# Graph kernel, stage 1: four gather buffers, composition lookup moved ahead, products over two PSUM banks

### What does this kernel compute?

```python
# stage 1: relational layer with attention
x, y = h[src], h[dst]
c = w_comp[etype]                                   # 16 coefficients per edge
msg = einsum('eb,ebo->eo', c, einsum('ei,bio->ebo', x, weight))
a = tanh(relu(sum((x @ A1_w.T + A1_b) * (y @ A2_w.T + A2_b + rel_emb[etype]), -1) / sqrt(32)))
nei = segment_sum(a[:, None] * msg, dst)
curr = h[src[last_edge_of_each_node]] @ self_loop_weight
x = layernorm(x + relu(where(in_deg > 0, nei + curr, 0)))
# stage 2: weighted Laplacian
x = layernorm(x + segment_sum(w[:, None] * (x[dst] - x[src]), src))
```

### What does the change do?

There are four `gx` buffers and four `gathered` semaphores in place of two; the slot helper unrolls its loop four groups at a time and peels four groups at each end. A gather of group t now waits for group t-4 to have been turned. The composition lookup is its own function and stands on TensorE directly behind the first `repeat_comp` of a slot; the copy of its result stands ahead of the copy of the turned features on ScalarE. The products `z` are made two PSUM banks at a time, with two semaphore counts per group in place of four.

```diff
-        gx = [sb(f"gx{i}", [P, STREAMS, SRCW]) for i in range(2)]
+        gx = [sb(f"gx{i}", [P, STREAMS, SRCW]) for i in range(4)]
-        gathered = [sem(f"gathered{i}") for i in range(2)]
+        gathered = [sem(f"gathered{i}") for i in range(4)]
@@ slots
-            peeled(range(first, 6))
-            whole = GROUPS - 2 * (-(-ahead // 2))
-            with eng.Fori(3, whole // 2) as i:
-                for b in range(2):
-                    slot(at(2 * i + b, i, b), lambda k: True)
-            peeled(range(whole, last))
+            peeled(range(first, 4))
+            with eng.Fori(1, GROUPS // 4 - 1) as i:
+                for u in range(4):
+                    slot(at(4 * i + u, i, u), lambda k: True)
+            peeled(range(GROUPS - 4, last))
@@ GpSimd
-                need(po, p1_ready, t - 1)
+                need(po, p1_ready, t - 3)
-                gather0(t, t % 2)
+                gather0(t, t % 4)
@@ TensorE, repeat_comp
+                need(pe, z_ready, 2 * (t - 1) + h + 1)
                 for k in (2 * h, 2 * h + 1):
-                    need(pe, z_ready, KT * (t - 1) + k + 1)
-                    te.matmul(rep_ps[:, k, :], rep[:, k * P:(k + 1) * P], compT[b][:, :], start=True, stop=True
-                              ).then_inc(rep_ready, 1)
+                    m = te.matmul(rep_ps[:, k, :], rep[:, k * P:(k + 1) * P], compT[b][:, :], start=True, stop=True)
+                m.then_inc(rep_ready, 1)
@@ TensorE, look_up in two functions; slot
-            def look_up(t, b, half):
-                pe.wait_ge(type_hot_ready, t + 1)
+            def look_up_rel(t, b, half):
                 ...
                 m.then_inc(rel_ready, 1)
+
+            def look_up_comp(t, b, half):
+                pe.wait_ge(type_hot_ready, t + 1)
                 need(pe, comp_copied, t)
                 ...
                 if has(0):
                     repeat_comp(*it(0), 0)
+                if has(1):
+                    look_up_comp(*it(1))
+                if has(0):
                     sum_score(*it(0))
                 ...
-                    look_up(*it(1))
+                    look_up_rel(*it(1))
@@ ScalarE
-                need(act, comp_ready, t - 1)
+                need(act, rel_ready, t - 1)
                 ...
                 if has(1):
+                    copy_comp(*it(1))
                     copy_xs(*it(1))
                 if has(2):
                     type_one_hot(*it(2))
-                if has(1):
-                    copy_comp(*it(1))
@@ VectorE
-            def times_x(t, b, half, k):
-                ve.wait_ge(rep_ready, KT * t + (k + 1))
-                if k == 0:
+            def times_x(t, b, half, h):
+                ve.wait_ge(rep_ready, 2 * t + (h + 1))
+                if h == 0:
                     ve.wait_ge(xs_copied, t + 1)
                     need(ve, msg_ready, t - 1)
-                v.tensor_tensor(z[b][:, k, :], rep_ps[:, k, :], xsT[b][:, :], ALU.mult).then_inc(z_ready, 1)
+                ks = slice(2 * h, 2 * h + 2)
+                v.tensor_tensor(z[b][:, ks, :], rep_ps[:, ks, :],
+                                xsT[b][:, :].unsqueeze(1).to_broadcast([P, 2, STREAMS * P]), ALU.mult).then_inc(z_ready, 1)
@@ slot
                     times_x(*it(0), 0)
-                    times_x(*it(0), 1)
                 if has(-1):
                     weigh(*it(-1))
                 if has(0):
-                    times_x(*it(0), 2)
+                    times_x(*it(0), 1)
                 if has(-1):
                     add_up(*it(-1), isinstance(it(-1)[0], int) and it(-1)[0] == 0)
-                if has(0):
-                    times_x(*it(0), 3)
```

More of the change, by code:

```diff
@@ L417, in pairs, with slots, at, there @@
                     step(2 * i + b, b)
[L419 to L424, removed]
+        def slots(eng, slot, first, last):
+            def at(t, i, u):
+                def there(k, n=2):
+                    return t + k, (u + k) % n, i * (4 // n) + (u + k) // n
                 return there
@@ L428, in peeled @@
                 for t in ts:
-                    slot(at(t, t // 2, t % 2), lambda k: 0 <= t + k < GROUPS)
-            peeled(range(first, 6))
-            whole = GROUPS - 2 * (-(-ahead // 2))
-            with eng.Fori(3, whole // 2) as i:
-                for b in range(2):
-                    slot(at(2 * i + b, i, b), lambda k: True)
-            peeled(range(whole, last))
+                    slot(at(t, t // 4, t % 4), lambda k: 0 <= t + k < GROUPS)
+            peeled(range(first, 4))
[3 more added lines that the diff above has]
+            peeled(range(GROUPS - 4, last))
         sides = []
@@ L539, in slot @@
                     store_sums(*it(-2))
-            slots(sp, slot, -3, GROUPS + 2, ahead=3)
+            slots(sp, slot, -3, GROUPS + 2)
             for b in range(2):
@@ L774, in messages @@
             def messages(t, b, half, scored):
-                pe.wait_ge(z_ready, KT * (t + 1))
+                pe.wait_ge(z_ready, 2 * (t + 1))
                 if scored:
@@ L784, in messages, with turn_x @@
                 m.then_inc(msg_ready, 1)
-            def turn_x(t, b, half):
-                pe.wait_ge(gathered[b], (half + 1) * (16 * STREAMS))
+            def turn_x(t, b, quarter):
+                pe.wait_ge(gathered[b], (quarter + 1) * (16 * STREAMS))
                 need(pe, xs_copied, t)
@@ L791, in turn_x, with turn_p1 @@
                 m.then_inc(xs_ready, 1)
-            def turn_p1(t, b, half):
+            def turn_p1(t, b, quarter):
                 need(pe, prod_ready, t)
@@ L824, in slot @@
                     repeat_comp(*it(0), 0)
+                if has(1):
+                    look_up_comp(*it(1))
+                if has(0):
                     sum_score(*it(0))
                 if has(1):
-                    turn_x(*it(1))
+                    turn_x(*it(1, 4))
                 if has(-1):
@@ L832, in slot @@
                 if has(1):
-                    turn_p1(*it(1))
+                    turn_p1(*it(1, 4))
                     turn_fill(*it(1))
-                    look_up(*it(1))
+                    look_up_rel(*it(1))
                 if has(-2):
@@ L918, in copy_comp @@
                 act.wait_ge(comp_ready, t + 1)
-                need(act, rep_ready, KT * (t - 1))
+                need(act, rep_ready, 2 * (t - 1))
                 sc.activation(compT[b][:, :], comp_ps[0:3 * NB, :], ACT.Copy).then_inc(comp_copied, 1)
@@ L923, in copy_xs @@
                 act.wait_ge(xs_ready, t + 1)
-                need(act, z_ready, KT * (t - 1))
+                need(act, z_ready, 2 * (t - 1))
                 sc.activation(xsT[b][:, :], xs_ps[:, :], ACT.Copy).then_inc(xs_copied, 1)
```

### What does the profiler show before the change?

The page is one execution under the profiler, slowest core; times in us unless marked ns, Lnnn a source line. Parts: engine busy times, 40 slices in busy tenths (PEclk is TensorE's granted clock), DMA queues, the critical chain, the costliest instruction groups (busy, mean ns, idle before and its releaser), DMA issues.

```text
span 1565.7 us, 34678 instructions
## 1 busy us (share of the span) xinstructions
PE 1194.0 (76%) x11240; PEld 720.4 (46%) x11241; DVE 1046.7 (67%) x2640; ACT 835.7 (53%) x1482; POOL 949.2 (61%) x968
## 2 busy tenths in 40 slices
PE   1599906889888989888888700688888879888885
PEld 0233303444444455444444300466666656666664
DVE  9547733776666676666767634677777777777776
ACT  1445603555444444444544200677777777777874
POOL 5000065676556666656666676777777777777772
PEclk9999999998778888878988555899999999999998
DMA  2701053555444455445445411111111111111110
GB/s 59 231 11 32 1 104 73 100 104 94 88 76 87 89 89 90 88 84 92 95 90 91 103 21 22 12 13 13 12 13 13 13 12 13 13 13 12 13 13 15
DMA packets 214119, 86.55 MB, mean 55 GB/s; under 512 B 188357, under 2 KB 204712, under 8 KB 213961
## 3 DMA queue, kind: packets, MB, share of 16 engines
q0 software_dynamic: 36912, 45.90, 17.3%
q1 hardware_dynamic: 176887, 39.90, 12.8%
q10 hardware_dynamic: 290, 0.41, 0.1%
HBM read 67.01 MB, written 19.13 MB: 55 GB/s over the span
## 4 chain that ended last, share of the span: by engine, by line
POOL 36%; PE 35%; issue 14%; DMA 6%; DVE 5%; ACT 3%; SPq 0%; POOLq 0%; DVEq 0%
POOL gx L664 27%; PE ps L782 8%; PE ps L766 7%; DMA gx<-src_tab,sidx 5%; PE ps L790 4%; POOL gx L635 3%; ACT compT L920 3%; PE ps L699 2%; PE ps L772 2%; PE ps L796 2%; POOL arena L650 2%; POOL fill_tab L624 2%; PE ps L811 2%; POOL arena L655 1%; PE ps L710 1%
## 5 line engine op out<-in xcount | busy, mean ns | idle before, releaser
L852 PE MATMUL ps<-arena 128*128 128x272 bf16 (+2 forms) x3744 | 477.2, 286 | 180.4 <-DVE arena L1323 180.3
L635 POOL DMA_INDIRECT gx<-src_tab,sidx x416 | 396.9, 954 | 237.6 <-PE ps L796 132.4
L664 POOL DMA_INDIRECT gx<-x_tab,idx_dst x416 | 432.2, 1039 | 139.8 <-issue 132.0
L852 PEld LDWEIGHTS ps<-arena 128*128 128x128 bf16 x3744 | 356.4, 98 | 301.7 <-DVE arena L1323 216.7
L1196 DVE TENSOR_TENSOR z<-ps,xsT 128x512 f32<-128x512 f32 x416 | 275.0, 682 | 31.5 <-PE ps L766 28.7
L1323 DVE TENSOR_TENSOR arena<-arena 128x1020 bf16<-128x1020 bf16 x416 | 283.9, 683 | 0.0
L970 ACT ACTIVATE arena<-iota_k,arena 128x384 bf16<-128x384 f32 x416 | 230.0, 600 | 5.8 <-PE ps L852 5.8
L766 PE MATMUL ps<-compT,rep 48*128 48x512 bf16 x416 | 144.7, 433 | 52.6 <-ACT compT L920 52.6
L973 ACT ACTIVATE arena<-arena,ones 128x1536 bf16<-128x1536 bf16 x104 | 163.9, 1576 | 3.4
L782 PE MATMUL ps<-z,base_w 128*32 128x128 f32 x3328 | 151.0, 338 | 3.4 <-DVE z L1196 0.9
L1217 DVE SCALAR_TENSOR_TENSOR valT<-attT,ps 128x128 f32<-128x128 f32 x104 | 29.9, 287 | 170.1 <-PE ps L782 169.3
(11 more groups left out here) (243 smaller groups left out, 1382.7 us busy)
## 6 DMA issues: line engine op xcount, KB each, us to landing
types_b<-type_tab SPq DMA_DIRECT2D x104, 86.0 KB
fill_tab<-arena SPq DMA_DIRECT2D x8, 832.0 KB, 10.2
gx<-src_tab,sidx POOLq DMA_INDIRECT x416
fill<-fill_tab SPq DMA_DIRECT2D x104, 64.0 KB
scan_tab<-sum_rows SPq DMA_DIRECT2D x104, 64.0 KB, 1.9
gx<-x_tab,idx_dst POOLq DMA_INDIRECT x416
keep_all<-keep_tab SPq DMA_DIRECT2D x4, 768.0 KB, 16.1
src_tab<-x_sb SPq DMA_DIRECT2D x4, 400.0 KB, 10.9
```

What stands on the lines that cost most here:

```text
L635: g.indirect_dma_start(gx[b][:, c % STREAMS, :], None, src_tab, bass.IndirectOffsetOnAxis(sidx[:, c:c + 1], 0)).then_inc(gathered[b], 16)
L664: g.indirect_dma_start(g1[b][:, c % GC, :], None, x1_tab, bass.IndirectOffsetOnAxis(idx_dst[:, c:c + 1], 0)).then_inc(gathered1[b], 16)
L852: m = te.matmul(sums[h], row_hot[b][:, j, h * P:(h + 1) * P], spread[b][:, j, a, 0:cols], start=False, stop=True, skip_group_check=True)
```

### How long did it take before?

| | before |
|---|---|
| median of 3 runs | 1575.26 us (1565.88 to 1583.37) |
| profiled execution: time, span | 1567.53 us, 1565.7 us |
| PE busy, PEld busy | 1194.0 us (76%), 720.4 us (46%) |
| DVE busy | 1046.7 us (67%) |
| ACT busy | 835.7 us (53%) |
| POOL busy | 949.2 us (61%) |
| chain that ended last | POOL 36%, PE 35%, issue 14%, DMA 6%, DVE 5%, ACT 3% |

### Did it help?

Change in run time: +0.88%.

The changed kernel took 1586.88 us (median of 6 runs, 1584.05 to 1592.96), beside 1573.85 us for the kernel before (6 runs): ratio 1.0088, 95% interval 1.0045 to 1.0131. It is slower by under one per cent. The first gather of stage 2 starts at 996.8 us in the profiled execution (span 1588.3 us), at 974.9 us before; nearly all of the difference (21.9 of 22.6 us of span) lies ahead of it.

The account below looks back on a forecast made before the run. The prediction took stage 1 to be bound by the two-buffer gather loop and partly by TensorE's lower clock. Saving 0.8 us in each of 104 groups, 83 us, took 1575 to about 1492 us, range 1455 to 1540.

Parts of the forecast that it names:

- The gather loop holds stage 1 back, at 6.1 us a group, and four buffers take it away.: Stage 1: gathers, landing and use with two buffers take 6.1 us a group; four leave GpSimd's 4.83 below 5.14.
- The early lookup takes out at most half of TensorE's wait for the copied composition (52.6 us in all).: TensorE, stage 1: the 52.6 us wait goes, half at most on the path, since VectorE's loop is nearly as long.
- Merging the products halves their count, and counts for nothing.: Products in stage 1: merging halves their count but not their elements, so no gain was counted.
- Fewer stalls leave TensorE at its faster level more often, so 15% of groups stay at 6.52 us.: Stage 1: 15% of groups at 6.52 us, the rest 5.1, mean 5.3; 104 groups save 83 us.
- The strongest way to the other side: the clock falls without any gather stall, 1620 us.: Stage 1: clock stays low, every group 6.52 us, 45 us more; slower by over 1% had chance 0.04.

### Why was the prediction wrong?

The forecast was 1492 us, faster; measured were 1586.88 us, ratio 1.0088. The main cause is one part of the change, the product over two PSUM banks that follows the weighing. It makes the loop of each group a little longer, TensorE idles a little more in it, and TensorE's clock then falls to 1.2 GHz for about half of the time of three groups in four (granted clock 0.79 in stage 1). With the four buffers, the early lookup and the products per bank again the kernel took 1483.67 us (ratio 0.9425), so the merged products cost about 0.066 of the time before, some 104 us.

- *The gather loop holds stage 1 back, at 6.1 us a group, and four buffers take it away.* Right that four buffers help: alone they gave 1491.69 us (0.9481), the gathers 5.30 us a group in place of 6.09, TensorE's granted clock from 300 to 750 us 0.95 in place of 0.84. The working was wrong, and that it met the measured 6.09 us was luck: a loop of 6.1 us would hold up every group, but with two buffers TensorE waited for a gather only 18 times in 104 groups, 15.9 us in all, and groups followed each other in 5.14 us where nothing stalled. The gain of some 82 us is much more than these waits, so most of it must have come through the clock; no run parted the two.
- *The early lookup takes out at most half of TensorE's wait for the copied composition (52.6 us in all).* Right in kind: the wait went to 0.0, and with the buffers in place the lookup is worth 8 us (1483.67 against 1491.69). The rest became a wait for VectorE ahead of the score matmul.
- *Merging the products halves their count, and counts for nothing.* This is the step that failed. The elements are the same (one product 1.22 us in place of two of 0.69 and 0.67), but the merged second product needs both repeat matmuls and starts 0.45 us after the weighing of the messages in place of 0.23, while the two single ones overlapped, so that merging saved only some 0.04 us. From weighing to the next score's input it is 3.08 us in place of 2.93, a group at the higher clock 5.28 us in place of 5.13, and TensorE's idle time before the score 0.70 us in place of 0.56. By itself that is 104 x 0.15 = 16 us, an estimate. With only the first pair merged, which is ready before VectorE comes to it, the kernel took 1480.30 us, with only the second 1628.22 us.
- *Fewer stalls leave TensorE at its faster level more often, so 15% of groups stay at 6.52 us.* Right without the merged second product (with the four buffers alone 12 of 84 groups from 300 to 760 us were slow, over 6.1 us), wrong with it: 55 of 71 were, and the granted clock of stage 1 fell to 0.79, with no gather stall left (0.3 us). The forecast tied the clock to stalls; idle times of 0.7 us in each group were enough. Three filler matmuls a group in that wait, with all of the change in place, held the clock at 1.00 and gave 1478.06 us (0.9385), which shows that the clock is what the time went to.
- *The strongest way to the other side: the clock falls without any gather stall, 1620 us.* This is what came, at 1586.88 us and not 1620, since about one group in four still ran fast; with only the second pair merged every group was slow, and it took 1628.22 us. This way had been given too small a chance.

The Trainium skill, "TensorE: Matmul & The Clock Gate", section "What's actually happening", says that the throttled level is the default and that activity releases it. This trace agrees: 1.00 ahead of the wait, 0.50 behind it, 1.00 again once TensorE had been busy without a break, and 1.00 from 300 to 750 us in the kernel with the filler matmuls. The same page's section "A second HAM failure mode: psum-queue depth-cycling" tells of a kernel whose short idle times between groups of matmuls made the clock swing; the rows of the changed kernel show such a swing with 0.70 us of idle time a group.

Left open: groups with 0.55 to 0.63 us of idle time before the score mostly stay at the higher level and groups with 0.70 us mostly do not, but the runs do not show what exactly tips the clock. With the products merged and the lookup late the idle time was 0.50 and 0.14 us, hardly more than 0.63, and the clock fell all the same (0.80); there the loop was the longer one too. With the idle time filled, the longer loop stayed at 1.00. No run lengthened the idle time without the loop.

### What carries over to other kernels?

Merge instructions over banks only where the merged one would not have to wait for its second half: merging the pair that was ready early cost nothing, merging the pair on the loop cost some 10% (1480.30 us with the first pair merged, 1628.22 with the second, 1483.67 with neither). Where TensorE is not the bottleneck but its matmuls stand on a loop with another engine, read the granted clock within a group: a loop 0.15 us longer cost some 16 us by itself and, of 104 us in all, some 88 us more through the clock, both estimates. A few filler matmuls in a wait tell in one run whether the clock is the cause. Here the kernel with them was also as fast as the best one without (1478.06 against 1480.30 us, runs that overlap); filler beside products per bank was not tried.

### What did the runs show of the hardware?

The clock fell and rose within single groups: 1.00 from 707.0 to 708.0 us, 0.50 from 708.5 to 711.5 us, 1.00 from 712.0 to 714.0 us, at a group of 6.69 us. The slow groups, 55 of 71 from 300 to 760 us, go like this: at the lower level TensorE had no idle time (3.00 of 3.00 us busy) and the clock rose behind that, and at the higher level it idled again, 0.70 us, and the clock fell behind that. Adding 98.7 us of busy matmuls (3 a group) to TensorE made the kernel 109 us shorter (1586.88 to 1478.06 us, medians).
